# Layer 3 of a four-layer network: its gates spread once, and the open half of its channel mix normed, turned and queued in another order

## The chip, the core and the metric

One core of a Trainium2 chip runs the whole network in one launch. The metric is the time of one execution on the device in microseconds (us). The engines are TensorE (PE), VectorE (DVE), ScalarE (ACT), GpSimd (POOL) and SyncE (SP), which issues the DMAs.

## The reference

Four layers, each a modulated norm, an attention, a gated residual, a second modulated norm, a feed-forward part and a gated residual, over 16 sequences of 256 tokens with 128 channels. The change lies in layer 3, whose feed-forward part is a channel mix of each token with the one ahead of it:

```python
sa, ca, ga, sb, cb, gb = (mod[:, 0], mod[:, 1], mod[:, 2], mod[:, 3], mod[:, 4], mod[:, 5])
...
h = _layernorm(x, axis=-1) * (1 + ca) + sa
x = x + ga * _L3_attn_ref(h, L3_attn_W_qkv, L3_attn_b_qkv, L3_attn_W_out, L3_attn_b_out)
h = _layernorm(x, axis=-1) * (1 + cb) + sb
x = x + gb * _L3_ffn_ref(h, L3_ffn_W_r, L3_ffn_W_k, L3_ffn_W_v, L3_ffn_mu_r, L3_ffn_mu_k)
...
x_prev = jnp.concatenate([jnp.zeros((B, 1, C), x.dtype), x[:, :-1, :]], axis=1)
xr = mu_r * x + (1.0 - mu_r) * x_prev
xk = mu_k * x + (1.0 - mu_k) * x_prev
r = jax.nn.sigmoid(jnp.einsum('btc,dc->btd', xr, W_r))
k = jnp.einsum('btc,dc->btd', xk, W_k)
k_act = jnp.square(jax.nn.relu(k))
out = r * jnp.einsum('btc,dc->btd', k_act, W_v)
```

## The kernel before

The residual `X` stays on the chip as 32 tiles of 128 tokens, worked in 8 chunks of four tiles. Each engine runs its own list of instructions in order and meets the others at semaphores; the order is written out by hand, stage by stage, and a stage can carry the end of the stage ahead (`tail`) and the start of the next (`Guest`).

**Gates.** `Modulation.sync` (L353) stores a layer's two gates to HBM and spreads the first half (the attention's gate, 128 channels) over all partitions into `GA[:, :, 0:128]`, a DMA of 1024 KB; `second_gates` (L361) later spreads the other half into `GA[:, :, 128:256]`. For layer 3 the first is issued during layer 2's experts and the second in layer 3's attention (L2840). Layer 3's attention doesn't read `GA`: its gate is `GT`, made by `vector_shifts`. The mix reads the second half: POOL multiplies W_v with it into `GWV` (L3022 to L3026, behind `ld_gf`).

**Layer 3's attention** (`layer3_attention`, L2472) runs 64 units in a loop over t, 4 units to a group, 16 groups. A group's queries and keys are split in three on POOL (`Parts.gpsimd`, L1841 to L1849), sent to HBM by SP in 12 DMAs (`Parts.out`, L1863) and fetched again stacked in 2 (`Parts.back`, L1872). SP goes group by group: send g, then fetch g-1. After fetching group 5 it waits for `gated`, spreads the second gates (L362) and loads the mix's weights (L2841), and goes on with sending group 7. PE waits for the fetched group at its first unit (`wait_back`). At t = 42 the mix starts as a guest, with chunks 0 to 3; the residual of chunk c gets the attention's output in a piece `y` (four transposes, L2623, and an add on DVE, L2723), of chunks 4 to 7 only at the end.

**The mix** (`layer3_mix`, L2880). A chunk goes through: statistics on DVE (L176, L179), the reciprocal deviation on POOL (L184, L186), the norm on DVE (L231, `normed`), four transposes on PE (L242, `turn`, piece "ln"), shift and scale on ACT (`modulated_tiles`), keys on PE (two matmuls of 512 columns), relu and square on ACT, gates on PE (eight of 128 columns), sigmoid on ACT, values on PE (four), and on DVE a multiply and an add to `X` (`vector_add`, L2958, L2960); SP stores the chunk. Chunks 0 to 3 run beside the attention. Chunks 4 to 7 run after it and are open to the end; `steps(t)` sets their order:

```python
def steps(t):

    return [(4 + t - late, p) for late, p in ((1, "ln"), (2, "val"), (-1, "y"), (1, "key"), (1, "gate")) if 0 <= t - late < 4]
```

Of the kernel before, what the change touches and what calls it, by code (L numbers as in the profile page):

```python
# [58 lines left out]
class Guest:  # L59
# [13 lines left out]
    x_ready: Callable = None  # L73
    bank: Callable = None
# [7 lines left out]
def program(nc, dr, out, stages=STAGES):  # L82
    ctx = ExitStack()
    with ctx:
# [110 lines left out]
        class Norm:  # L195
# [27 lines left out]
            def normed(self, e, c, i0=0, i1=4):  # L223
                if i0 == 0:
                    e.wait_ge(rstd_made, self.c0 + c + 1)
                    if c or self.last:
                        s = self.slots["ln", c - 1] if c else self.last.slots["ln", 7]
                        e.wait_ge(s.full, s.n)
                k0 = self.slot(c)
                for i in range(i0, i1):  # L230
                    t = e.tensor_scalar(XN[:, i, :], X[:, self.tiles(c)[i], :], mv[:, k0 + i, 0:1], rs[:, k0 + i:k0 + i + 1],  # L231
                                        ALU.subtract, ALU.mult)
                if i1 == 4:
                    t.then_inc(normed_made, 1)

# [22 lines left out]
            def modulated_tiles(self, e, c, dst):  # L258

                s = self.slots["ln", c]  # L260
                e.wait_ge(s.full, s.n)
                for i, tile in enumerate(self.tiles(c)):
# [38 lines left out]
        class Modulation:  # L301
# [52 lines left out]
            def sync(self, e):  # L354

                e.wait_ge(gates_made, self.k + 1)
                e.dma_start(dr["gates"], self.gr[0:16, :]).then_inc(st_gates, 16)
                e.wait_ge(st_gates, 16 * (self.k + 1))
                e.dma_start(GA[:, :, 0:128], dr["gates"][:, 0:128].partition_broadcast(128)).then_inc(ld_ga, 16)
# [2111 lines left out]
        def layer3_attention():  # L2471
# [11 lines left out]
            bias_scaled, q_out = sem("bias_scaled3"), sem("q_out3")  # L2483
# [235 lines left out]
            def vector_y(e, c):  # L2719
                s = slots["y", c]  # L2720
                bk = empty(e, s)
                xs = X[:, 8 * (c % 4):8 * (c % 4) + 8, :].rearrange("p (i h) c -> p i h c", h=2)[:, :, c // 4, :]
                e.tensor_tensor(xs, xs, bk[:, :].rearrange("p (i c) -> p i c", i=4), ALU.add).then_inc(s.free, 1)  # L2723
# [123 lines left out]
            own_end = Guest(4, lambda i: take("y", 4 + i, ring=BK[5:8]), lambda e, i: tensor_y(e, 4 + i), lambda e, i: vector_y(e, 4 + i),  # L2847
                            lambda e, i: None, lambda e, i: None, nothing)
            _, guest = yield start, own_end

            def x_ready(e, c):
                s = slots["y", c]
                e.wait_ge(s.free, s.n)

# [9 lines left out]
            guest.x_ready, guest.mem_free, guest.bank = x_ready, mem_free, bank  # L2864
# [15 lines left out]
        def layer3_mix():  # L2880
# [3 lines left out]

            own, own_g = Own(sem("mix_v")), Own(sem("mix_g"))
# [9 lines left out]
            gated_weights, mixed = sem("gated_weights"), sem("mixed")  # L2895
            r0 = residuals[0]
# [12 lines left out]
            def steps(t):  # L2909

                return [(4 + t - late, p) for late, p in ((1, "ln"), (2, "val"), (-1, "y"), (1, "key"), (1, "gate")) if 0 <= t - late < 4]

            def take(c, p, bank):
                if p in ("ln", "key", "gate", "val"):
                    slots[p, c] = bank()

            def tensor_piece(e, c, p):
                if p == "ln":
# [43 lines left out]
            def scalar_piece(e, c, p):  # L2962
                if p == "ln":
                    norm.modulated_tiles(e, c, lambda i: HP[c % 4][:, i, 1:129])
# [48 lines left out]
            def gpsimd_hosted(e, i):  # L3013
# [18 lines left out]
            def tensor(e):  # L3032
                tail.tensor(e, 0)
                start.mem_free(e)
                for t in range(6):
                    for c, p in steps(t):
                        if p == "y":
                            tail.tensor(e, c - 4)
                        else:
                            tensor_piece(e, c, p)  # L3040

            def vector(e):
                tail.vector(e, 0)
                vector_stats(e, 4)
                for t in range(6):
                    if t == 0:
                        tail.vector(e, 1)
                    if t < 4:
                        norm.normed(e, 4 + t)
                    if t >= 2:  # L3050
                        vector_add(e, 2 + t)
                    if 0 < t < 3:
                        tail.vector(e, t + 1)
                    if t < 3:
                        vector_stats(e, 5 + t)

            def scalar(e):
                for t in range(6):
                    for c, p in steps(t):
                        scalar_piece(e, c, p)  # L3060

            def gpsimd(e):
                for c in range(4, 8):
# [11 lines left out]
            tail.take(0)  # L3075
            for t in range(6):
                for c, p in steps(t):
                    if p == "y":
                        tail.take(c - 4)
                    else:  # L3080
                        take(c, p, lambda: next(ring).use())
# [170 lines left out]
```

## Time and profile before

| What | us |
|---|---|
| three timed runs: median (lowest to highest) | 2943.94 (2940.37 to 2947.51) |
| the profiled execution's own time | 2945.17 |
| its span in the trace | 2943.2 |
| PE busy in the span | 2781.4 (95%) |
| DVE, ACT, POOL busy | 2119.8, 1699.4, 1042.9 |

The profiled execution lies 1.2 us over the median; 2.0 us of its time lie outside the span. Rows of a timeline give a start and a duration from the span's start; in brackets stands how long the engine had been idle ahead of it, and what ended that. Neighbouring instructions of one line are merged, and their number is given behind an x. PE's durations are modelled and can overlap the next row.

### The profile page before, as it was taken

What the parts mean: (1) busy time and instruction counts of PE and PEld (TensorE: products, weight loads), DVE (VectorE), ACT (ScalarE), POOL (GpSimd) and SP (SyncE); (2) the same over time, 40 slices, a digit from 0 to 9 for tenths busy, and PEclk for the clock granted to TensorE, in tenths of its full rate; (3) what the DMA queues carried; (4) which work ended last, traced back from release to release, by engine and by line L of the source; (5) the groups of instructions that cost most, each with busy time, mean ns of one, the idle gap of its engine ahead of it and who ended that gap; (6) DMA issues with size and microseconds to landing.
All of it is one profiled execution on the core that took longest, in us unless ns stands there. A gap on an engine that the chain in (4) does not pass through costs nothing.

```text
span 2943.2 us, 68984 instructions
## 1 busy us (share of the span) xinstructions
PE 2781.4 (95%) x25484; PEld 1872.1 (64%) x25484; DVE 2119.8 (72%) x5800; ACT 1699.4 (58%) x4109; POOL 1042.9 (35%) x1420
## 2 busy tenths in 40 slices
PE   6999999989999999999999799999989988998897
PEld 2666666666666656666666455577767765666675
DVE  6988888855666566666666599746678886887674
ACT  3888888873333377777776477634325544333665
POOL 6888888821000011111111355312243330114441
PEclk9999999999999999999999899999989999999999
DMA  3111111132000011111111555200045442345750
GB/s 106 26 25 26 30 31 31 31 83 92 15 1 1 1 36 31 31 31 30 31 31 32 145 148 146 77 1 16 1 121 139 127 126 60 70 91 142 198 172 26
DMA packets 194060, 188.01 MB, mean 64 GB/s; under 512 B 14544, under 2 KB 170256, under 8 KB 192960
## 3 DMA queue, kind: packets, MB, share of 16 engines
q1 hardware_dynamic: 193728, 183.61, 24.6%
q8 instruction: 205, 3.36, 0.5%
q14 instruction: 127, 1.04, 0.1%
HBM read 130.24 MB, written 53.31 MB: 62 GB/s over the span
## 4 chain that ended last, share of the span: by engine, by line
PE 75%; DVE 10%; ACT 6%; issue 3%; POOL 2%; SPq 2%; DMA 1%; DVEq 0%; ACTq 0%; POOLq 0%
PE pb L160 68%; ACT big L941 4%; PE pb L637 3%; ACT big L157 2%; DVE big L2182 2%; DVE big L811 2%; PE pb L570 1%; SPq L1863 1%; PE pb L2153 1%; DMA big<-parts 1%; DVE big L231 1%; DVE big L2673 1%; PE pb L242 1%; DVE big L721 0%; DVE big L794 0%
## 5 line engine op out<-in xcount | busy, mean ns | idle before, releaser
L160 PE MATMUL pb<-big 64*128 64x256 bf16 (+12 forms) x20300 | 2522.1, 330 | 100.1 <-DVE big L2182 37.3
L160 PEld LDWEIGHTS pb<-big 128*128 128x128 f32 (+5 forms) x20300 | 1571.5, 145 | 851.1 <-issue 506.2
L157 ACT ACTIVATE big<-pb 128x512 f32<-128x512 f32 (+7 forms) x1444 | 828.3, 623 | 552.5 <-PE pb L160 313.1
L157 ACT ACTIVATE big<-pb,big 128x512 f32<-128x512 f32 (+2 forms) x536 | 315.5, 616 | 550.4 <-PE pb L160 484.3
L2182 DVE TENSOR_REDUCE big<-pb 128x4 f32<-128x1024 f32 (+1 forms) x256 | 278.4, 1087 | 81.7 <-PE pb L160 77.1
L171 POOL TENSOR_TENSOR big<-big 128x128 f32<-128x128 f32 x192 | 84.9, 456 | 654.6 <-DVE big L168 654.6
L941 ACT ACTIVATE big<-big 128x256 f32<-128x256 f32 x512 | 253.9, 498 | 68.0 <-DVE big L816 66.9
L941 ACT ACTIVATE big<-pb,big 128x128 f32<-128x128 f32 (+1 forms) x512 | 256.7, 526 | 62.3 <-DVE big L796 62.1
L811 DVE CUSTOM_DVE_ANT_0 big<-pb,big 128x256 f32<-128x256 f32 x512 | 186.6, 421 | 99.3 <-PE pb L160 99.3
L1537 DVE SCALAR_TENSOR_TENSOR big<-pb,big 128x128 f32<-128x128 f32 x512 | 144.1, 344 | 138.2 <-PE pb L160 137.4
L1020 POOL TENSOR_TENSOR big<-big 128x512 f32<-128x512 f32 x128 | 160.1, 1279 | 229.5 <-DMA big<-recip 229.3
L1515 DVE SCALAR_TENSOR_TENSOR big<-pb,big 128x512 f32<-128x512 f32 x200 | 148.5, 749 | 90.8 <-PE pb L160 60.6
L184 POOL TENSOR_SCALAR big<-big 128x4 f32<-128x4 f32 (+1 forms) x104 | 27.1, 260 | 507.6 <-DVE big L179 507.6
L637 PEld LDWEIGHTS pb<-big 64*128 64x128 f32 x3584 | 144.9, 139 | 76.4 <-ACT big L941 59.8
L637 PE MATMUL pb<-big 64*128 64x64 f32 x3584 | 157.0, 224 | 26.6 <-ACT big L941 25.5
L994 POOL TENSOR_TENSOR big<-big 128x32 f32<-128x32 f32 x32 | 174.1, 5441 | 2.7
L721 DVE TENSOR_TENSOR big<-pb,big 128x512 f32<-128x512 f32 x256 | 163.8, 680 | 12.8 <-PE pb L160 10.3
L878 DVE COPY big<-pb 128x384 f32<-128x384 f32 (+1 forms) x256 | 156.9, 613 | 2.0 <-PE pb L637 1.8
L985 POOL TENSOR_TENSOR big<-big 128x256 f32<-128x256 f32 x128 | 83.7, 654 | 83.7 <-DVE big L721 80.5
L570 PEld LDWEIGHTS pb<-big 128*128 128x128 f32 x512 | 64.0, 143 | 75.2 <-issue 65.4
L941 ACT ACTIVATION_READ_ACCUMULATOR big<-pb,big 128x1 f32 x512 | 111.4, 218 | 0.0
L231 DVE TENSOR_SCALAR big<-big 128x128 f32<-128x128 f32 x256 | 97.6, 435 | 14.6 <-POOL big L186 11.6
(145 smaller groups left out, 2192.2 us busy)
## 6 DMA issues: line engine op xcount, KB each, us to landing
big<-parts SPq DMA_DIRECT2D x96, 512.0 KB, 4.1
parts<-big SPq DMA_DIRECT2D x384, 96.0 KB, 2.4
big<-recip SPq DMA_DIRECT2D x64, 512.0 KB, 6.8
big<-comb SPq DMA_DIRECT2D x32, 512.0 KB, 8.3
parts<-big SPq DMA_DIRECT2D x192, 64.0 KB, 2.1
big<-gates SPq DMA_DIRECT2D x8, 1024.0 KB, 6.4
big<-in_wf SPq DMA_DIRECT2D x1, 3072.0 KB, 14.8
big<-scratch SPq DMA_DIRECT2D x1, 3072.0 KB, 17.3
```

What stands on the lines that cost most here:

```text
L157: return e.activation(o, i, f, bias=bias, scale=scale)
L160: return e.matmul(o, l, r_, start=start, stop=stop, skip_group_check=True)
L637: t = e.transpose(banks[2 * (p % 2) + half][:, 64 * at:64 * at + 64], PS[p % 2][rows, i, 128 * blk:128 * blk + 128], IDF[rows, rows])
L721: t = e.tensor_tensor(h3(D), h3(bk), TAB[:, 2 * qk + kk, tile, :].unsqueeze(1).to_broadcast([128, 8, 64]), ALU.mult)
L811: t = e.tensor_tensor_reduce(ps[:, i, x], banks[2 * (p % 2) + i][:, x], U[:, 2 * j + i, 128 - 128 * qt:384 - 128 * qt], 1.0, -3.0e38, ALU. ...
L878: e.tensor_copy(*turned_out(t - 1, 0)).then_inc(even_out, 1)
L941: t = e.activation(ps, banks[2 * s + i][:, at:at + w] if causal else ps, ACT.Exp, bias=NM[s][:, m:m + 1], scale=rstd_q(b)[:, qt, h:h + 1] ...
L994: e.tensor_tensor(half, half, HALF, ALU.pow).then_inc(rms_made, 1)
L1020: e.tensor_tensor(OT[k % 6], OT[k % 6], R[:, 2 * i:2 * i + 2, :], ALU.mult).then_inc(chunk_scaled, 1)
L1515: e.scalar_tensor_tensor(out=H[n % hn], in0=bk[:, :], scalar=B2[:, nf * u + f:nf * u + f + 1], in1=sg, op0=ALU.add, op1=ALU.mult).then_inc ...
L1537: x = e.scalar_tensor_tensor(out=ACC[s][:, i, :], in0=bk[:, 128 * i:128 * i + 128], scalar=CMB[s][:, E * i + u:E * i + u + 1], in1=ACC[s][ ...
L2182: e.tensor_reduce(m[:, :, 0:n, jj], two[:, :, 0:width].rearrange("p e (q x) -> p e q x", q=n), AXX, ALU.max, negate=True).then_inc(maxed, 1)
```

## The change

The gates: for layer 3 alone, `Modulation.sync` spreads the second half, into the place of the first; `second_gates(e, 3)` is gone, and POOL waits for `ld_ga` and reads the columns 0 to 127. The open half of the mix: chunk 4's `y`, statistics, deviation, norm, turn and shift are done in two halves of two tiles, with a PSUM bank for each; the adds of chunk 3 move behind chunk 5's statistics; `steps` becomes a list in which the next chunk's turn stands between a chunk's keys and its gates.

```diff
+                of = slice(128, 256) if self.k == 3 else slice(0, 128)
+                e.dma_start(GA[:, :, 0:128], dr["gates"][:, of].partition_broadcast(128)).then_inc(ld_ga, 16)
...
                     if g == 6:
                         e.wait_ge(gated, 96)
-                        second_gates(e, 3)
                         e.dma_start(WF[:, 0:dr["wf3"].shape[1]], dr["wf3"]).then_inc(ld_wf, 16)
...
-            own_end = Guest(4, lambda i: take("y", 4 + i, ring=BK[5:8]), lambda e, i: tensor_y(e, 4 + i), lambda e, i: vector_y(e, 4 + i),
+            own_end = Guest(4, lambda i: take("y", 4 + i), lambda e, i: tensor_y(e, 4 + i),
+                            lambda e, i, *half: vector_y(e, 4 + i, *half), lambda e, i: None, lambda e, i: None, nothing)
...
-                return [(c, p) for c in range(4) for p, at in pieces if 6 * c + at == i]
+                return [(c, p) for c in range(4) for p, at in pieces if 6 * c + at + (c == 3 and p == "val") == i]
...
+            steps = [(4, "y"), (5, "y"), (4, "ln"), (4, "key"), (5, "ln"), (6, "y"), (4, "gate"), (4, "val"), (7, "y")]
+            for c in range(5, 8):
+                steps += [(c, "key")] + [(c + 1, "ln")] * (c < 7) + [(c, "gate"), (c, "val")]
...
+            def tensor_first(e):
+
+                for key, i0, normed, n in (("half", 0, half_normed, 1), ("ln", 2, normed_made, norm.c0 + 5)):
+                    s = slots[key, 4]
+                    e.wait_ge(normed, n)
+                    bk = fill(e, s)
+                    for i in range(i0, i0 + 2):
+                        t = e.transpose(bk[:, 128 * i:128 * i + 128], XN[:, i, :], IDF)
+                    t.then_inc(s.full, 1)
...
+                    if c == 4:
+                        norm.modulated_tiles(e, c, lambda i: HP[c % 4][:, i, 1:129], 0, 2, "half")
+                    norm.modulated_tiles(e, c, lambda i: HP[c % 4][:, i, 1:129], 2 * (c == 4))
...
-                    if p == "val":
+                    if p == "val" and c < 3:
                         vector_add(e, c)
...
-                    e.wait_ge(ld_gf, 64)
-                    e.tensor_tensor(GWV[:, q, :], WV.unsqueeze(1).to_broadcast([128, 4, 128]), GA[:, q, 128:256],
+                    e.wait_ge(ld_ga, 64)
+                    e.tensor_tensor(GWV[:, q, :], WV.unsqueeze(1).to_broadcast([128, 4, 128]), GA[:, q, 0:128],
...
             def vector(e):
...
+                k0 = norm.slot(4)
+                tail.vector(e, 0, 0, 2)
+                start.half_ready(e)
+                stats_vector(e, own, [X[:, i, :] for i in by_places(4)[:2]], k0, half_mean)
+                tail.vector(e, 0, 2, 4)
+                start.x_ready(e, 4)
+                norm.stats(e, 4, 2, 4)
+                tail.vector(e, 1)
+                e.wait_ge(half_rstd, 1)
+                s = slots["ln", 3]
+                e.wait_ge(s.full, s.n)
+                norm.normed(e, 4, 0, 2, half_normed)
+                e.wait_ge(rstd_made, norm.c0 + 5)
+                norm.normed(e, 4, 2, 4)
+                vector_stats(e, 5)
+                vector_add(e, 3)
+                norm.normed(e, 5)
+                tail.vector(e, 2)
+                vector_stats(e, 6)
+                tail.vector(e, 3)
+                norm.normed(e, 6)
+                vector_stats(e, 7)
+                vector_add(e, 4)
+                norm.normed(e, 7)
+                for c in range(5, 8):
+                    vector_add(e, c)
...
+                e.wait_ge(half_mean, 1)
+                rstd_gpsimd(e, own_g, 2, norm.slot(4), half_rstd)
+                e.wait_ge(mean_made, norm.c0 + 5)
+                rstd_gpsimd(e, own_g, 2, norm.slot(4) + 2, rstd_made)
+                for c in range(5, 8):
```

SP's issues in layer 3's attention, from the fetch of group 5 on. Before:

```order
L1872 DMA big<-parts 128x2048 x2
L362 DMA big<-gates 128x16x128
L2841 DMA big<-in_wf 128x386
L1863 DMA parts<-big 64x3x256 x8
L1863 DMA parts<-big 64x2x256 x4
```

And with the change, from the same fetch on:

```order
L1878 DMA big<-parts 128x2048 x2
L2847 DMA big<-in_wf 128x386
L1869 DMA parts<-big 64x3x256 x8
L1869 DMA parts<-big 64x2x256 x4
L1878 DMA big<-parts 128x2048 x2
```

The spread of 128x16x128 is gone, and the weights' load stands behind the fetch; nothing else of SP's list moves (in layer 2's experts the spread that stays has the same shape).

DVE where the attention ends; the two `L2706` are the outputs of its last two blocks of queries, `L2723` is a `y`, and `L2958`, `L2960` are chunk 3's multiply and add. Before:

```order
L2706 SCALAR_TENSOR_TENSOR big<-pb,big 128x16x8
L2958 TENSOR_TENSOR big<-big,pb 128x512
L2960 TENSOR_TENSOR big<-big 128x4x128
L2706 SCALAR_TENSOR_TENSOR big<-pb,big 128x16x8
L2723 TENSOR_TENSOR big<-big,pb 128x4x128
L176 BN_STATS big<-big 128x6 x4
L179 BN_AGGR big<-big 128x2 x4
L2723 TENSOR_TENSOR big<-big,pb 128x4x128
L231 TENSOR_SCALAR big<-big 128x128 x4
L176 BN_STATS big<-big 128x6 x4
L179 BN_AGGR big<-big 128x2 x4
L231 TENSOR_SCALAR big<-big 128x128 x4
```

And with the change, where `L2712`, `L2729`, `L177`, `L180`, `L233` and `L2985` are the former `L2706`, `L2723`, `L176`, `L179`, `L231` and `L2958`:

```order
L2712 SCALAR_TENSOR_TENSOR big<-pb,big 128x16x8 x2
L2729 TENSOR_TENSOR big<-big,pb 128x2x128
L177 BN_STATS big<-big 128x6 x2
L180 BN_AGGR big<-big 128x2 x2
L2729 TENSOR_TENSOR big<-big,pb 128x2x128
L177 BN_STATS big<-big 128x6 x2
L180 BN_AGGR big<-big 128x2 x2
L2729 TENSOR_TENSOR big<-big,pb 128x4x128
L233 TENSOR_SCALAR big<-big 128x128 x4
L177 BN_STATS big<-big 128x6 x4
L180 BN_AGGR big<-big 128x2 x4
L2985 TENSOR_TENSOR big<-big,pb 128x512
```

Chunk 3's multiply and add are now below chunk 5's statistics, and `y`, statistics and deviation of chunk 4 come in pairs of tiles.

PE in the same place, from chunk 3's values on; `L2623` is a `y`, `L242` a turn, 128x512 the keys, and 128x128 x8 the gates. Before:

```order
L160 MATMUL pb<-big 128x128 x5
L2623 MATMUL pb<-big 128x128 x8
L242 MATMUL pb<-big 128x128 x4
L2623 MATMUL pb<-big 128x128 x4
L160 MATMUL pb<-big 128x512 x2
L160 MATMUL pb<-big 128x128 x8
L242 MATMUL pb<-big 128x128 x4
L160 MATMUL pb<-big 128x128 x4
L2623 MATMUL pb<-big 128x128 x4
L160 MATMUL pb<-big 128x512 x2
L160 MATMUL pb<-big 128x128 x8
```

And with the change, where `L2629` is a `y`, `L2939` chunk 4's turn in halves, `L246` a turn, and x12 the gates with the values behind them:

```order
L161 MATMUL pb<-big 128x128 x5
L2629 MATMUL pb<-big 128x128 x8
L2939 MATMUL pb<-big 128x128 x4
L161 MATMUL pb<-big 128x512 x2
L246 MATMUL pb<-big 128x128 x4
L2629 MATMUL pb<-big 128x128 x4
L161 MATMUL pb<-big 128x128 x12
L2629 MATMUL pb<-big 128x128 x4
L161 MATMUL pb<-big 128x512 x2
L246 MATMUL pb<-big 128x128 x4
L161 MATMUL pb<-big 128x128 x12
```

The turn of the next chunk stands behind the keys and ahead of the gates, and within the first x5 the last block's output projection is now ahead of the four values.

## Rows read from the trace of the kernel before

**Rows 1.** windows: stretch, length, busy us by engine, granted clock, DMA

```profile
2768.30:2771.60 3.30, 3.30 (x40) 2.61 (x37) 0.89 (x1) 1.79 (x3) 0.00 (x0) 0.50 0.40 92
2905.50:2912.40 6.90, 1.06 (x8) 0.86 (x8) 5.08 (x18) 0.00 (x0) 1.26 (x2) 0.94 0.13 38
2911.70:2918.40 6.70, 5.18 (x12) 3.08 (x13) 4.84 (x24) 1.50 (x4) 1.46 (x3) 0.50 0.01 2
2918.50:2940.00 21.50, 18.69 (x125) 14.89 (x123) 8.88 (x25) 11.48 (x24) 2.30 (x3) 1.00 0.13 37
```

**Rows 2.** timeline of PE in layer 3's attention: start, us, instructions, idle before

```profile
2767.31 2.92 PE L160 MATMUL pb<-big 64*128 64x512 bf16 x58 [3.75 <-DMA big<-parts]
...
2770.43 2.64 PE L160 MATMUL pb<-big 128*128 128x256 f32 x30
...
2774.37 2.07 PE L160 MATMUL pb<-big 64*128 64x512 bf16 x58 [0.47 <-DVE big L2673]
...
2781.28 2.02 PE L160 MATMUL pb<-big 128*128 128x256 f32 x30
```

**Rows 3.** timeline of SP in the same stretch, each piece one or more DMA issues

```profile
2747.00 0.43 SPq L362 DMA_DIRECT2D big<-gates  x1
2747.48 3.82 SPq L2841 DMA_DIRECT2D big<-in_wf  x1
2751.40 9.47 SPq L1863 DMA_DIRECT2D parts<-big  x12
2760.97 1.03 SPq L1872 DMA_DIRECT2D big<-parts  x2
```

**Rows 4.** timeline of SP in layer 1, the load behind its own spread of gates

```profile
1034.70 1.74 SPq L1039 DMA_DIRECT2D big<-in_c  x1
```

**Rows 5.** timeline of SP in layer 1, two loads behind a pair of return copies

```profile
1720.81 0.81 SPq L1872 DMA_DIRECT2D big<-parts  x2
1721.66 0.43 SPq L2428 DMA_DIRECT2D big<-in_wa  x1
```

**Rows 6.** timeline of POOL, the first split of the group that SP sends next

```profile
2747.07 0.61 POOL L1841 CAST big<-big 128x512 bf16<-128x512 f32 x1 [1.49 <-DVE big L2687]
```

**Rows 7.** timeline of DVE from the last head to the end

```profile
2906.67 0.34 DVE L2706 SCALAR_TENSOR_TENSOR big<-pb,big 128x128 f32<-128x128 f32 x1
2907.83 0.69 DVE L2723 TENSOR_TENSOR big<-big,pb 128x512 f32<-128x512 f32 x1 [0.81 <-PE pb L2623]
2908.55 0.87 DVE L176 BATCH_NORM_STATS2 big<-big 128x6 f32<-128x128 f32 x4
2909.46 0.38 DVE L179 BATCH_NORM_AGGREGATE big<-big 128x2 f32<-128x6 f32 x4
...
2911.31 1.11 DVE L231 TENSOR_SCALAR big<-big 128x128 f32<-128x128 f32 x4 [0.90 <-POOL big L186]
...
2939.83 0.69 DVE L2960 TENSOR_TENSOR big<-big 128x512 f32<-128x512 f32 x1
```

**Rows 8.** timeline of ACT in the same stretch

```profile
2904.37 0.28 ACT L157 ACTIVATE big<-pb 128x128 f32<-128x128 f32 x1 [0.76 <-PE pb L2654]
2913.63 1.50 ACT L157 ACTIVATE big<-pb,big 128x128 f32<-128x128 f32 x4 [8.99 <-PE pb L242]
...
2924.66 0.60 ACT L157 ACTIVATE big<-pb 128x512 f32<-128x512 f32 x1 [2.08 <-PE pb L160]
```

**Rows 9.** timeline of PE in the same stretch

```profile
2915.19 5.37 PE L160 MATMUL pb<-big 128*128 128x512 f32 x20 [0.74 <-ACT big L157]
...
2922.64 3.77 PE L160 MATMUL pb<-big 128*128 128x512 f32 x20 [0.32 <-ACT big L157]
2926.25 0.60 PE L242 MATMUL pb<-big 128*128 128x128 f32 x4
2926.68 1.06 PE L160 MATMUL pb<-big 128*128 128x128 f32 x8
...
2934.34 4.66 PE L160 MATMUL pb<-big 128*128 128x512 f32 x28 [0.75 <-ACT big L157]
```

More of the change, by code:

```diff
@@ L73 @@
     x_ready: Callable = None
+    half_ready: Callable = None
     bank: Callable = None
@@ L221, in rstd, with normed @@
                 rstd_gpsimd(e, self.og, 4, self.slot(c), rstd_made)
-            def normed(self, e, c, i0=0, i1=4):
-                if i0 == 0:
+            def normed(self, e, c, i0=0, i1=4, half=None):
+                if i0 == 0 and not half:
                     e.wait_ge(rstd_made, self.c0 + c + 1)
@@ L234, in normed @@
                     t.then_inc(normed_made, 1)
+                elif half:
+                    t.then_inc(half, 1)
             def turn(self, e, c):
@@ L256, in modulated, with modulated_tiles @@
                 t.then_inc(s.free, 1)
-            def modulated_tiles(self, e, c, dst):
-                s = self.slots["ln", c]
+            def modulated_tiles(self, e, c, dst, i0=0, i1=4, key="ln"):
+                s = self.slots[key, c]
                 e.wait_ge(s.full, s.n)
-                for i, tile in enumerate(self.tiles(c)):
+                for i, tile in list(enumerate(self.tiles(c)))[i0:i1]:
                     b, d = tile // 2, dst(i)
@@ L2717, in vector_hosted, with vector_y @@
                     vector_piece(e, g, p)
-            def vector_y(e, c):
+            def vector_y(e, c, i0=0, i1=4):
                 s = slots["y", c]
                 bk = empty(e, s)
-                xs = X[:, 8 * (c % 4):8 * (c % 4) + 8, :].rearrange("p (i h) c -> p i h c", h=2)[:, :, c // 4, :]
-                e.tensor_tensor(xs, xs, bk[:, :].rearrange("p (i c) -> p i c", i=4), ALU.add).then_inc(s.free, 1)
+                xs = X[:, 8 * (c % 4):8 * (c % 4) + 8, :].rearrange("p (i h) c -> p i h c", h=2)[:, i0:i1, c // 4, :]
+                t = e.tensor_tensor(xs, xs, bk[:, :].rearrange("p (i c) -> p i c", i=4)[:, i0:i1, :], ALU.add)
+                t.then_inc(s.free if i1 == 4 else half_added, 1)
             def vector(e):
@@ L2895, in layer3_mix @@
             gated_weights, mixed = sem("gated_weights"), sem("mixed")
+            half_mean, half_rstd, half_normed = (sem(f"half_{n}") for n in ("mean", "rstd", "normed"))
             r0 = residuals[0]
@@ L3032, in tensor @@
             def tensor(e):
[L3033 to L3040, printed above, removed]
-            def vector(e):
[L3043 to L3055, printed above, removed]
+                for n, (c, p) in enumerate(steps):
+                    if n == 2:
+                        start.mem_free(e)
+                    if p == "y":
+                        tail.tensor(e, c - 4)
+                    else:
+                        tensor_piece(e, c, p)
@@ L3057, in scalar @@
             def scalar(e):
-                for t in range(6):
-                    for c, p in steps(t):
-                        scalar_piece(e, c, p)
+                for c, p in steps:
+                    scalar_piece(e, c, p)
             def gpsimd(e):
-                for c in range(4, 8):
+                e.wait_ge(half_mean, 1)
+                rstd_gpsimd(e, own_g, 2, norm.slot(4), half_rstd)
+                e.wait_ge(mean_made, norm.c0 + 5)
+                rstd_gpsimd(e, own_g, 2, norm.slot(4) + 2, rstd_made)
@@ L3074, in layer3_mix @@
             tail, _ = yield start, None
[L3075 to L3081, printed above, removed]
+            for c, p in steps:
+                if p == "y":
+                    tail.take(c - 4)
+                else:
+                    take(c, p, lambda: next(ring).use())
             yield Stage(tensor, vector, scalar, gpsimd, sync)
```

17 lines of the change are left out of this document (9 added, 8 removed).

## The prediction

> **What bounds the kernel now.** I read the windows first, for the stretches in which PE is not at full clock; then the timelines of PE and SP where layer 3's attention stands still, and of all engines from its end to the last store. Ahead of that the change touches only the columns that one spread reads.
>
> In the attention PE stands idle for 3.75 us until a fetched group lands, and resumes at 2767.31 [rows 2]. That fetch was issued at 2760.97, 6.34 us ahead; SP reached it late: it spread the gates (0.43 us), needed 3.82 us to issue the small load of the mix's weights, and then sent the next group in 9.47 us [rows 3]. Behind PE's pause the granted clock is 0.50 (1.2 of 2.4 GHz) in a stretch of 3.3 us in which PE is busy throughout [rows 1].
>
> At the end the path runs through all engines in turn. From the last block's output on DVE to the first exposed norm it takes 4.6 us (2906.67 to 2911.31) [rows 7], to the first keys 8.5 us (2915.19) [rows 9]. PE is busy for 1.06 of the 6.9 us ahead of 2912.4, and the clock is 0.50 in the 6.7 us from 2911.7 on; after that it is 1.00 [rows 1]. From chunk 5's keys to chunk 7's pass 11.70 us, 5.85 us a chunk [rows 9]: keys and gates 3.61 us (2922.64 to 2926.25), then the next chunk's turn, then ACT's shift of 1.50 us [rows 8], for which the next keys wait while PE has only the values to do.
>
> A measurement of this kernel can tell about 0.2% (5.9 us) from no change.
>
> **The change, part by part.**
>
> *The spread removed.* SP saves its 0.43 us for certain. The question is whether the weights' issue of 3.82 us was slow because of it. Two rows decide: in layer 1 the tiny load behind the spread of gates took 1.74 us [rows 4], and a load right behind the two fetches took 0.43 us [rows 5]. So I take 0.43 us for the load behind the fetch; bounds 0.43 and 3.82. SP is then free for the next group at about 2747.5; its first split is done on POOL at 2747.68 [rows 6], so the 12 sends start at 2747.75 in place of 2751.40. They took 9.47 us [rows 3]; the spread's transfer is no longer among theirs, and I take 9 us. The fetch is issued at 2756.8 and, at the same 6.34 us, usable at 2763.1. PE arrives at 2763.56 (2767.31 less 3.75): the stall goes, 3.7 us. With it goes the low clock behind it: the x58 took 2.92 us against 2.07, the x30 2.64 against 2.02 [rows 2], some 1.5 us together. That is 5.2 us at best. What is late next is SP itself, whose sends and fetch come to 10.5 us a group (9.47 and 1.03), about as long as PE takes for its four units (2770.43 to 2781.28, 10.85 us with the low clock at their head); of the 5.2 us I let 0.4 go there: **4.8 us** (bounds 0.5, if the load is slow anyway, and 5.2). The spread that stays has the same size and place, a stage ahead of POOL's need: nothing. Nothing behind the attention runs by a time of its own, so I let the gain come through to the end.
>
> *Chunk 3's values.* On PE the last block's output projection now goes ahead of the four values. It waits for ACT's copy, done at 2904.65 [rows 8]; the output on DVE, 0.34 us, then runs beside the values. Projection and values take PE some 1.1 us (the values alone 1.06 us busy, with their last one's way through the array [rows 9]), so it comes to chunk 4's `y` at 2905.8. Before, DVE's add began 0.82 us behind the output that released the transposes (2907.01 to 2907.83); without the wait on DVE I take 0.7. The add begins at 2906.5 in place of 2907.83: 1.3 us earlier, since the output no longer stands behind the multiply and add of chunk 3 [rows 7].
>
> *The halves.* An add of 512 columns takes 0.69 us and an operation of 128 columns 0.34 [rows 7], so by the line between them one of 256 takes 0.46. DVE then does: `y` 0.46, two statistics 0.44 and two aggregates 0.19, each with 0.04 between, and the same again: 2908.8; chunk 5's `y`, 0.69: 2909.5; the first half of the norm, 0.56 (a half of 1.11): 2910.0. From the aggregates' end to the norm pass 1.47 us through POOL (2909.84 to 2911.31); a half on POOL I price like a whole. The second half may start at 2910.3 and ends at 2910.8 in place of 2912.4. From there two turns and two shifts are left: before, four of each took 2.71 us (2912.42 to 2915.13) [rows 7, 8]; I take 1.4. Keys of chunk 4 at 2912.3 in place of 2915.19: **2.9 us**, of which the halves are 1.5.
>
> The row of 512 columns against that of 128 shows 0.22 us of fixed time in each DVE instruction, so halving the `y` costs 0.23 us. The Trainium skill, in VectorE: DVE Perf Modes, section "The TRN2 errata", speaks against such halving: every instruction pays a fixed latency, and tiles of at least 512 elements are its remedy; its 120 cycles at 0.96 GHz would make the extra `y` cost 0.125 us (an estimate from that page), and the sum 0.1 us more. By that rule the split loses throughput; the trace agrees on the fixed cost, not on the loss, as DVE is not full here.
>
> *The turn between keys and gates.* Chunk 5's norm is next on DVE: statistics and aggregates of chunk 5 end at 2912.1, chunk 3's multiply and add (1.4 us) cover most of POOL's 1.47, and the norm ends at 2914.7. PE, at full clock done with chunk 4's keys at 2914.1 (a half of 3.61), waits 0.7 us, turns (0.43), does chunk 6's `y` (as long as a turn), the gates 1.8, the values 0.95 and chunk 7's `y`, and is at chunk 5's keys at 2918.9; the shift of that chunk (relu 0.60, a square as wide, 1.50 [rows 8]) has long run beside it. Before that was 2922.64. From then on PE goes without a gap: 3.61, 0.43 and 0.95 are 4.99 us a chunk against 5.85, twice: 1.7 us. DVE's part of a chunk (norm, `y`, statistics, multiply and add, 4.4 us by the same rows) fits. From chunk 7's keys to the end nothing changes [rows 7, 9]. At full clock the mix gains 3.7 and 1.7, **5.4 us**.
>
> *The clock.* PE still has a lull, from 2906.9 to 2912.3, with four turns in it: shorter than the one that was followed by 6.7 us of low clock, longer than the pause that was followed by 3.3 us [rows 1, 2]. A microsecond of PE's work at half clock costs 0.5 us; 4 us cost 2.0, of which the wait of 0.7 for the norm hides some 0.6. That leaves **4.0 us** (bounds 2.6, with 6.7 us at low clock, and 5.4).
>
> *Others.* SP's store of chunk 3 goes out later and holds up no other store. POOL has two instructions more, in its idle time; were it busy, the second half of the norm would wait for it, and the keys with it. DVE's first half stands behind two more waits, for its own add and for POOL; only what is listed stands behind them.
>
> **Sum.** 4.8 + 4.0 = 8.8 us off 2945.17 us of the profiled execution: 2936.4. It lies 1.2 us over the median of the runs shown, against which 8.8 us give 2935.1. I forecast **2935.2 us**.
>
> **Rivals.**
> 1. *The load is slow without the spread as well*: SP's queue is full of the fetches' packets, and the 3.82 us stay. For it: rows 4 and 5 come from another layer, where other transfers are under way. Against it: there, too, only the issue behind a spread is slow. The stall goes down by 0.5 us only; with the mix's 4.0: 2943.94 - 4.5 = 2939.4.
> 2. *The turn waits for the norm*: PE, in order, stands behind its keys until the next norm is there, and gates and values stand behind it. Each chunk then gives back what it gains, and of the mix only the earlier `y`, 1.4 us, is left: 2943.94 - 6.2 = 2937.7. For it: DVE, POOL and PE form a ring in the open half. Against it: my walk has 0.7 us of such waiting for chunk 5 and none to speak of behind.
> 3. *Slower: the clock stays down through the open half.* PE's work from chunk 4's keys on is four chunks of 4.99 us; at 1.2 GHz throughout it is 40 us, and the end comes at about 2953.7 in place of 2940.5, with the attention's gain still 8.4 us late: 2952.3. It decides from about 18 us of low clock more than I take, nearly the whole stretch. For it: the clock stayed down for 3 us of busy keys before [rows 1, 9]. Against it: behind 2918.5 it is 1.00 with PE busy 18.69 of 21.5 us, and the new order is denser. The Trainium skill (TensorE: Matmul & The Clock Gate, "What's actually happening") has the throttled clock as the default state, which activity releases; by that rule a stretch as busy as this one gets its clock back, and the trace agrees: 1.00 behind 2918.5.
> 4. *The change doesn't reach the path*: the stall moves to the next group's fetch, and the halves wait for each other: 1.5 us in all, 2942.4.
>
> **Numbers.** The forecast (7 to 10.6 us off) 0.62; rival 1 0.15; rival 2 0.11; rival 3 0.04; rival 4 0.08. The range takes in the forecast's own bounds, 2933.3 (5.2 and 5.4 off the median) to rival 1's 2939.4, and a microsecond or two by which the median of a few runs moves: 2931.0 to 2940.5; what is left out is rivals 3 and 4 and a part of what is beside all of them. Faster by over 0.2% means under 2938.05: the forecast nearly whole, half of rival 2, little of rival 1: 0.67. Slower by over 0.2%: rival 3 and an unseen cause, 0.06. Same: 0.27.
>
> **What would show it.** Right: SP's load of the weights at under 1 us, no stall of PE of over 1 us for a fetch at the seventh group, granted clock 1.00 there; the first exposed keys some 7.5 us earlier in the span than 2915.19; the last three chunks' keys 5 us apart. Wrong: a load of 3 us or more (rival 1), PE idle behind the keys (rival 2), 0.50 in the windows beyond 10 us of the open half (rival 3).

## The result and the profile after

| What | before | after |
|---|---|---|
| median of ten runs (lowest to highest), us | 2945.87 (2940.37 to 2951.80) | 2939.98 (2935.30 to 2941.32) |
| the profiled execution's own time, us | 2945.17 | 2937.82 |
| its span, us | 2943.2 | 2936.0 |
| layer 3's attention in the trace, us | 228.64 | 224.92 |
| the open half of the mix in the trace, us | 36.52 | 31.71 |

The ratio of the runs is 0.9979 (95% interval 0.9970 to 0.9987): 6.2 us faster, between 3.8 and 8.8, where 8.8 were forecast. That is just over the 0.2% that a measurement of this kernel can tell from no change.

The two last lines of the table are the measure of most of what follows. The attention is counted from SP's first send of layer 3 (2675.36 before, 2676.68 after) to PE's turn of the last block of queries (L2654 before at 2904.00, L2660 after at 2901.60), the open half from there to the end of the last add on DVE (2940.52 and 2933.31). Counting so leaves out the layers ahead, whose end differs between executions of one text: over the eleven traces of this study the first send lies between 2672.32 and 2680.20. The stages got 3.72 and 4.81 us shorter, 8.53 together; this trace's layer 3 began 1.32 us later, and the spans differ by 7.2.

SP from group 5's fetch on (timeline of SP; before: [rows 3]):

```profile
2746.40 1.03 SPq L1878 DMA_DIRECT2D big<-parts  x2
2747.47 0.43 SPq L2847 DMA_DIRECT2D big<-in_wf  x1
2748.01 10.17 SPq L1869 DMA_DIRECT2D parts<-big  x12
2758.28 1.04 SPq L1878 DMA_DIRECT2D big<-parts  x2
2759.41 8.79 SPq L1869 DMA_DIRECT2D parts<-big  x12
```

The load of the weights takes 0.43 us in place of 3.82. But the twelve sends behind it take 10.17 us, not 9, though POOL had made the last of their splits by 2750.10. The fetch leaves at 2758.28 and PE, for the same group as in [rows 2], starts 6.19 us later (timeline of PE; in brackets the idle time ahead):

```profile
2720.29 2.07 PE L161 MATMUL pb<-big 64*128 64x512 bf16 x58 [2.51 <-DMA big<-parts]
...
2764.47 2.07 PE L161 MATMUL pb<-big 64*128 64x512 bf16 x58 [1.49 <-DMA big<-parts]
...
2766.63 2.02 PE L161 MATMUL pb<-big 128*128 128x256 f32 x30
```

The stall of 3.75 us has shrunk to 1.49 and is not gone; behind it the x58 takes 2.07 us, its time at full clock. There are other stalls for a fetch. The longest of them, the third group's, lies ahead of the spread and was there before too (3.42 us, against 2.51 in the first row above):

```profile
2719.26 2.76 PE L160 MATMUL pb<-big 64*128 64x512 bf16 x58 [3.42 <-DMA big<-parts]
```

The view of PE's waits over the attention sums them up (waiter, releaser: us in total, times, longest). Before:

```profile
PE pb L160 <- DMA big<-parts: 7.3, 3, 3.8
```

After:

```profile
PE pb L161 <- DMA big<-parts: 4.7, 4, 2.5
```

So PE waits some 2.7 us less for fetches (the single stalls add up to 7.35 and 4.67). Of this 0.9 us lies at the third group, which the change to the gates doesn't reach; from the seventh group on it is 3.9 us before and 2.2 in after. The windows of after (stretch, length, busy us by engine, granted clock, DMA; before: [rows 1]):

```profile
2760.00:2765.00 5.00, 3.51 (x71) 2.67 (x62) 2.71 (x7) 2.47 (x5) 1.70 (x5) 1.00 0.92 300
2827.80:2831.10 3.30, 3.12 (x34) 2.62 (x33) 1.86 (x5) 2.67 (x6) 2.89 (x5) 0.50 0.48 100
2903.50:2909.70 6.20, 1.90 (x14) 1.22 (x12) 5.30 (x24) 1.42 (x4) 2.08 (x5) 1.00 0.01 3
2909.70:2913.10 3.40, 3.26 (x4) 1.40 (x5) 2.12 (x6) 0.09 (x1) 1.09 (x2) 0.50 0.27 77
2913.20:2933.00 19.80, 18.51 (x129) 14.98 (x127) 10.93 (x34) 11.26 (x24) 2.52 (x4) 1.00 0.15 41
```

The half clock at the seventh group is gone, but one has come at 2827.8, where before had none. In the open half the low clock lasts 3.4 us in place of 6.8.

The end of the attention and the first exposed chunk, on DVE (before: [rows 7]):

```profile
2902.82 0.35 DVE L2712 SCALAR_TENSOR_TENSOR big<-pb,big 128x128 f32<-128x128 f32 x1 [1.02 <-PE pb L161]
2904.15 0.42 DVE L2729 TENSOR_TENSOR big<-big,pb 128x256 f32<-128x256 f32 x1 [0.98 <-PE pb L2629]
2904.61 0.49 DVE L177 BATCH_NORM_STATS2 big<-big 128x6 f32<-128x128 f32 x2
...
2905.30 0.39 DVE L2729 TENSOR_TENSOR big<-big,pb 128x256 f32<-128x256 f32 x1
...
2906.24 0.25 DVE L180 BATCH_NORM_AGGREGATE big<-big 128x2 f32<-128x6 f32 x2
2906.41 0.65 DVE L2729 TENSOR_TENSOR big<-big,pb 128x512 f32<-128x512 f32 x1
2906.98 1.27 DVE L233 TENSOR_SCALAR big<-big 128x128 f32<-128x128 f32 x4
...
2910.91 1.12 DVE L233 TENSOR_SCALAR big<-big 128x128 f32<-128x128 f32 x4 [0.17 <-POOL big L187]
```

On POOL, the power of a half (128x2) and of a whole chunk (128x4):

```profile
2905.79 0.72 POOL L187 TENSOR_TENSOR big<-big 128x2 f32<-128x2 f32 x1
...
2909.85 1.02 POOL L187 TENSOR_TENSOR big<-big 128x4 f32<-128x4 f32 x1
```

And on PE (before: [rows 9]):

```profile
2901.60 0.33 PE L2660 MATMUL pb<-big 128*128 128x128 f32 x1 [0.53 <-DVE big L1916]
...
2907.83 0.91 PE L2939 MATMUL pb<-big 128*128 128x128 f32 x4 [3.28 <-DVE big L233]
2909.84 3.59 PE L161 MATMUL pb<-big 128*128 128x512 f32 x4 [1.09 <-ACT big L158]
2913.26 0.60 PE L246 MATMUL pb<-big 128*128 128x128 f32 x4
...
2917.25 1.88 PE L161 MATMUL pb<-big 128*128 128x512 f32 x4
2919.22 0.66 PE L246 MATMUL pb<-big 128*128 128x128 f32 x4
...
2924.12 0.60 PE L246 MATMUL pb<-big 128*128 128x128 f32 x4
```

From the last block's turn (L2660) to the first exposed keys pass 8.24 us (2901.60 to 2909.84), against 11.19 before (2904.00 to 2915.19). Between two chunks' turns (L246) pass 4.90 us; before, keys stood 5.85 us apart. No gap stands ahead of a turn: the norm of the next chunk is never late here.

### The profile page after: what moved, and what is told of

Same layout as the page of the kernel before. It is cut to its first block, busy times and chain, and to the rows that moved or that the text cites. A ratio compares the mean times of both kernels' runs of the same rounds, so it can differ in the third digit from the quotient of the medians.

```text
span 2936.0 us, 68986 instructions
## 1 busy us (share of the span) xinstructions
PE 2779.8 (95%) x25484; PEld 1870.2 (64%) x25484; DVE 2121.7 (72%) x5801; ACT 1699.2 (58%) x4109; POOL 1042.3 (36%) x1422
## 3 DMA queue, kind: packets, MB, share of 16 engines
q14 instruction: 128, 1.04, 0.1%
## 4 chain that ended last, share of the span: by engine, by line
PE 76%; DVE 10%; ACT 6%; issue 3%; SPq 2%; POOL 2%; DMA 1%; DVEq 0%; ACTq 0%; POOLq 0%
PE pb L161 68%; ACT big L947 4%; PE pb L643 3%; ACT big L158 2%; DVE big L2188 2%; DVE big L817 2%; PE pb L576 1%; SPq L1869 1%; PE pb L2159 1%; DVE big L233 1%; PE pb L246 1%; DVE big L2679 1%; DMA big<-parts 1%; DVE big L727 1%; DVE big L800 0%
## 5 line engine op out<-in xcount | busy, mean ns | idle before, releaser
L185 POOL TENSOR_SCALAR big<-big 128x4 f32<-128x4 f32 (+2 forms) x105 | 27.1, 258 | 504.0 <-DVE big L180 503.9
L233 DVE TENSOR_SCALAR big<-big 128x128 f32<-128x128 f32 x256 | 97.3, 433 | 8.2 <-POOL big L187 8.1
```

## The experiments

The stage lengths as defined above, in us, from one trace of each kernel. "Low" is how long the clock was at 0.50 in the open half; the last column is the part of PE's waits for fetches from the seventh group on, behind the place of the spread.

| kernel | attention | open half | low | load's issue | PE's waits for fetches | from the seventh group on |
|---|---|---|---|---|---|---|
| before | 228.64 | 36.52 | 6.83 | 3.82 | 7.3 | 3.9 |
| after | 224.92 | 31.71 | 3.41 | 0.43 | 4.7 | 2.2 |
| gates_only | 225.53 | 36.46 | 6.83 | 0.43 | 3.6 | 0.4 |
| mix_only | 227.94 | 32.81 | 6.83 | 3.60 | 7.2 | 3.2 |
| swap | 230.16 | 36.74 | 10.24 | 0.43 | 8.2 | 4.0 |
| old_turn | 223.88 | 34.95 | 6.83 | 0.43 | 3.0 | none |
| no_halves | 225.14 | 34.00 | 6.83 | 0.43 | 4.2 | 0.4 |
| val_early | 222.01 | 33.83 | 6.83 | 0.43 | 3.3 | 1.0 |
| fetch_early | 219.96 | 31.71 | 3.41 | 0.59 | none | none |
| warm | 225.68 | 30.59 | 0 | 0.43 | 5.4 | 1.2 |
| early_warm | 220.76 | 30.58 | 0 | 1.62 | 1.0 | 1.0 |

### The two parts alone

gates_only is the kernel before with the one change of the gates:

```diff
+                of = slice(128, 256) if self.k == 3 else slice(0, 128)
+                e.dma_start(GA[:, :, 0:128], dr["gates"][:, of].partition_broadcast(128)).then_inc(ld_ga, 16)
...
-                        second_gates(e, 3)
```

> The kernel before with the change to the gates alone. Theory A (the load's slow issue and PE's stall come from the spread): SP issues the load in under 1 us, the stall of PE at the seventh group falls from 3.75 us to under 2, the attention from its first send to the last block's turn takes about 224.9 us as with the whole change (228.6 before), and the time falls by 3.5 to 5 us. Theory B (the attention got its 3.7 us by chance): under 1 us. The open half keeps its 36.5 us from the last block's turn to the last add.

Measured: 2944.47 us median of 12 runs against 2947.16 of 23 of before, ratio 0.9988 (0.9977 to 0.9998). Attention 225.53 (3.1 us less than before), open half 36.46 (as before). At the seventh group PE doesn't stall for the fetch.

mix_only is the changed kernel with the second spread put back:

```diff
-                of = slice(128, 256) if self.k == 3 else slice(0, 128)
-                e.dma_start(GA[:, :, 0:128], dr["gates"][:, of].partition_broadcast(128)).then_inc(ld_ga, 16)
+                e.dma_start(GA[:, :, 0:128], dr["gates"][:, 0:128].partition_broadcast(128)).then_inc(ld_ga, 16)
...
+                        second_gates(e, 3)
```

> The whole change but with the gates spread in two halves as before. If the two parts add: 4.0 to 5 us less than before, the open half 31.7 us from the last block's turn to the last add (36.5 before, 31.7 with the whole change), the attention 228.6 us with PE's stall of about 3.7 us. If the parts share a cause the two times saved don't add up to that of the whole change (about 5.9 us by the medians, 8.5 us by the two stages of the traces).

Measured: 2940.41 us median of 12 runs, ratio to the same runs of before 0.9978 (0.9968 to 0.9987). Attention 227.94, open half 32.81 (3.71 us less), with 6.83 us of low clock; 31.7 were expected, which after had with 3.41. The stall at the seventh group is 2.30 us where 3.7 were expected, and the x58 behind it takes its 2.07 us of full clock:

```profile
2764.56 2.07 PE L161 MATMUL pb<-big 64*128 64x512 bf16 x58 [2.30 <-DMA big<-parts]
```

What follows: each part acts in its own stage and leaves the other within 0.7 us of what it was, by the traces. By the runs the parts give 3.5 and 6.5 us and the whole 6.2; the intervals (0.6 to 6.8, 3.8 to 9.4 and 3.8 to 8.8) are too wide to say whether the parts add.

### Is the load slow because of the spread?

swap is the kernel before with the load issued ahead of the second spread:

```diff
-                        second_gates(e, 3)
                         e.dma_start(WF[:, 0:dr["wf3"].shape[1]], dr["wf3"]).then_inc(ld_wf, 16)
+                        second_gates(e, 3)
```

> The kernel before with the load of the mix's weights issued ahead of the spread of the gates. Theory A (the spread's many packets fill SP's queue and whatever is issued next waits): the load takes under 1 us, the first send behind the spread takes about 3 us more than its 0.6, and PE's stall stays at 3 to 4 us. Theory B (the load itself is slow behind two fetches): the load takes over 3 us again and the sends none of it.

SP in swap (timeline):

```profile
2750.48 1.03 SPq L1872 DMA_DIRECT2D big<-parts  x2
2751.55 0.43 SPq L2840 DMA_DIRECT2D big<-in_wf  x1
2752.03 0.43 SPq L362 DMA_DIRECT2D big<-gates  x1
2752.56 12.77 SPq L1863 DMA_DIRECT2D parts<-big  x12
2765.43 1.03 SPq L1872 DMA_DIRECT2D big<-parts  x2
```

and PE behind that fetch:

```profile
2770.58 2.07 PE L160 MATMUL pb<-big 64*128 64x512 bf16 x58 [3.05 <-DMA big<-parts]
```

What follows: behind the fetch the load takes 0.43 us, so it was the spread that made it slow, and rival 1 falls. The wait has only moved: the sends now stand behind the spread and take 12.77 us. Spread, load and twelve sends together are 13.72 us before (0.43, 3.82, 9.47), 13.63 in swap and 13.36 in mix_only. Without the spread, load and sends are 10.60 in after (0.43 and 10.17) and 8.76 to 9.41 in the five other kernels without it that keep the order of the sends. The spread costs SP's queue some 3 to 5 us in either order, and PE stalls for the fetch in either order; here, too, no low clock follows the stall. The one run took 2949.27 us; attention 230.16.

### The open half's three edits, one at a time

old_turn puts the next chunk's turn behind the gates again:

```diff
-            steps = [(4, "y"), (5, "y"), (4, "ln"), (4, "key"), (5, "ln"), (6, "y"), (4, "gate"), (4, "val"), (7, "y")]
+            steps = [(4, "y"), (5, "y"), (4, "ln"), (4, "key"), (4, "gate"), (5, "ln"), (6, "y"), (4, "val"), (7, "y")]
...
-                steps += [(c, "key")] + [(c + 1, "ln")] * (c < 7) + [(c, "gate"), (c, "val")]
+                steps += [(c, "key"), (c, "gate")] + [(c + 1, "ln")] * (c < 7) + [(c, "val")]
```

> The whole change, but the next chunk's turn stands behind the gates again, ahead of the values. If the turn's place is what shortens a chunk: from chunk 5's keys to chunk 7's 11.6 us (11.70 before, 9.7 with the change) and the open half about 33.5 us from the last block's turn to the last add in place of 31.7. If not, the open half stays within 0.3 us of 31.7.

PE in old_turn:

```profile
2919.22 3.77 PE L161 MATMUL pb<-big 128*128 128x512 f32 x20
...
2925.07 3.77 PE L161 MATMUL pb<-big 128*128 128x512 f32 x20 [0.75 <-ACT big L158]
```

The keys are 5.85 us apart again, with a gap of 0.75 us in which PE waits for ACT's shift [rows 9]. The open half is 34.95 us, against 32.81 in mix_only, which has as much low clock: the turn's place is worth 2.1 us. The run: 2941.9 us.

no_halves keeps the order and does chunk 4 in one piece (statistics, deviation, norm, turn, shift):

```diff
-                    if c == 4:
-                        norm.modulated_tiles(e, c, lambda i: HP[c % 4][:, i, 1:129], 0, 2, "half")
-                    norm.modulated_tiles(e, c, lambda i: HP[c % 4][:, i, 1:129], 2 * (c == 4))
+                    norm.modulated_tiles(e, c, lambda i: HP[c % 4][:, i, 1:129])
...
+                tail.vector(e, 0)
+                vector_stats(e, 4)
                 tail.vector(e, 1)
+                norm.normed(e, 4)
```

> The whole change, but chunk 4 in one piece again (one add, four statistics, one deviation, one norm, one turn). By the prediction's walk the halves bring the first exposed keys 1.2 to 1.5 us earlier, so from the last block's turn to these keys 9.4 to 9.8 us in place of 8.24, and the open half 33 us in place of 31.7 at the same granted clock. If the halves only pay fixed costs: 8.3 us or less.

```profile
2911.02 3.78 PE L161 MATMUL pb<-big 128*128 128x512 f32 x4 [1.60 <-ACT big L158]
```

These first exposed keys begin 9.75 us behind the last block's turn (2901.27), against 8.24 with halves: 1.5 us. The open half is 34.00, 1.2 us over mix_only's at the same low clock. The run: 2939.77 us.

val_early puts chunk 3's values, multiply and add back:

```diff
-                return [(c, p) for c in range(4) for p, at in pieces if 6 * c + at + (c == 3 and p == "val") == i]
+                return [(c, p) for c in range(4) for p, at in pieces if 6 * c + at == i]
...
-                    if p == "val" and c < 3:
+                    if p == "val":
...
-                vector_add(e, 3)
```

> The whole change, but chunk 3's values and its multiply and add at their place before. By the prediction's walk chunk 4's first add comes 1.3 us later: from the last block's turn to the first exposed keys 9.5 us in place of 8.24. If DVE's order there doesn't matter: 8.2 us.

```profile
2906.78 3.78 PE L161 MATMUL pb<-big 128*128 128x512 f32 x4 [0.90 <-ACT big L158]
```

The first exposed keys begin 9.50 us behind the last block's turn (2897.28): the later values are worth 1.3 us there, and 1.0 us of the open half (33.83 against 32.81). Its attention was the shortest of the six kernels without the spread and with the old order of sends (222.01, the others 223.88 to 225.68). Nothing in this edit reaches SP's groups, so a difference of 2 or 3 us between two attentions of single traces is not to be read as a cause. The run: 2936.75 us.

One at a time the three edits come to 4.4 us of the open half (2.14, 1.19 and 1.02), all together to 3.71 at the same low clock: each figure is good to some tenths only, or the edits overlap.

### Is the stall that stays SP's order?

fetch_early is the changed kernel with the fetch of group g-1 issued behind the first four of group g's twelve sends, in place of behind all twelve:

```diff
                 for g in range(3, 16):
-                    parts.out(e, g)
+                    parts.out(e, g, 0, 1)
                     parts.back(e, g - 1)
+                    parts.out(e, g, 1, 3)
```

> The whole change, and in layer 3's attention SP issues the fetch of the group ahead behind the first 4 of a group's 12 sends, not behind all. Theory A (PE's stalls that are left, 2.5 to 4 us at the third group and 0.3 to 1.5 us at later ones, come from the fetch's place in SP's queue): the stall at the third group falls under 1 us, the low clock behind it goes, and the attention takes 218 to 221 us from its first send to the last block's turn in place of 223.9 to 225.5. Theory B (SP's or the transfers' throughput sets the pace): the stalls move to later groups and the attention stays within 1.5 us of 224.8.

SP in fetch_early:

```profile
2744.95 3.01 SPq L1869 DMA_DIRECT2D parts<-big  x4
2748.05 1.03 SPq L1878 DMA_DIRECT2D big<-parts  x2
2749.18 9.00 SPq L1869 DMA_DIRECT2D parts<-big  x12
2758.28 1.04 SPq L1878 DMA_DIRECT2D big<-parts  x2
```

(the x12 are eight sends of one group and four of the next) and PE's waits over its attention:

```profile
PE pb L161 <- DVE big L2679: 9.5, 16, 1.5
PE pb L161 <- ACT big L158: 4.5, 6, 1.5
PE pb L2660 <- DVE big L1916: 2.7, 2, 2.1
PE pb L246 <- ACT big L158: 1.6, 3, 0.6
```

No wait for a fetch is left. The attention is 219.96 us, 4.96 less than after's, where the waits for fetches were 4.7 us. Over half of these (2.51) is the stall at the third group, which the kernel before has as well. Measured: 2930.49 us median of 6 runs (2927.84 to 2933.97) against 2946.88 of 11 of before, ratio 0.9944 (0.9929 to 0.9959). This beats both kernels: what was left in the attention was the fetch's place in SP's queue.

### Does the low clock in the open half cost anything?

warm is the changed kernel with 17 matmuls of no use, on a bank that nobody reads, in PE's lull ahead of the mix:

```diff
                     t.then_inc(s.full, 1)
+                busy(e, 4)
+
+            def busy(e, n):
+                for i in range(n):
+                    mm(e, banks[4][:, 0:128], IDF, IDF, True, True)
...
                         start.mem_free(e)
+                        busy(e, 13)
```

> The whole change, and PE does 13 matmuls of 128 columns ahead of chunk 4's turn and 4 behind it, into a bank that nobody reads, while it would wait. If the low clock costs what the traces of the whole change and of the mix alone differ by (31.71 us with 3.4 us at low clock, 32.81 with 6.8): granted clock 1.00 throughout the open half and about 30.6 us from the last block's turn to the last add. If they hold up the turn: 31.7 or more.

Windows of warm, the lull, the first keys, the rest:

```profile
2904.00:2908.00 4.00, 3.11 (x26) 2.73 (x25) 1.27 (x5) 1.21 (x4) 0.00 (x0) 1.00 0.00 0
2908.00:2912.00 4.00, 3.63 (x31) 3.20 (x29) 3.79 (x16) 0.16 (x1) 1.91 (x4) 1.00 0.01 4
2912.00:2936.00 24.00, 21.81 (x142) 16.86 (x142) 14.76 (x48) 12.61 (x28) 3.78 (x6) 1.00 0.16 45
```

and the turn behind the first exposed keys:

```profile
2915.82 0.66 PE L246 MATMUL pb<-big 128*128 128x128 f32 x4 [0.44 <-DVE big L233]
```

The clock is 1.00 throughout, and the open half 30.59 us: 1.1 less than after's 31.71, which had 3.4 us of low clock, as that is 1.1 less than mix_only's 32.81 with 6.8. At full clock the norm of chunk 5 is late for its turn by 0.44 us, which at half clock the keys hide. The run: 2940.43 us, with layer 3 begun at 2679.66, 3 us later than after's.

early_warm has the edits of fetch_early and warm together:

> Both edits at once: the return fetch issued behind the first four of the group's twelve sends, and 17 matmuls of no use (13 and 4) in TensorE's lull ahead of the mix. Theory (the two gains lie in different stages and add): layer 3's attention takes 219 to 222 us as with the early fetch alone (219.96), no stall for a fetched tile over 0.5 us; the granted clock is 1.00 from the last block's turn to the end, the mix takes 30.6 us instead of 31.71; the time is some 1 us below the early fetch's 2930.5, about 2929.4. Rival: the matmuls of no use delay the last values' turn, the mix takes 32 us or more at full clock, and the time is 2931 or above.

Measured: 2933.21 us median of 5 runs (2928.59 to 2933.76) against 2944.56 of 9 of before, ratio 0.9959 (0.9945 to 0.9973). By the trace the lengths of the stages are as expected (220.76 and 30.58, clock 1.00) but for one stall of 1.01 us for a fetch, where none of over 0.5 was expected:

```profile
2798.15 2.07 PE L161 MATMUL pb<-big 64*128 64x512 bf16 x58 [1.01 <-DMA big<-parts]
```

The time is not as expected (2929.4). The ratio's interval overlaps that of fetch_early, so the 1.1 us of the warm-up is not seen in the runs, and early_warm is not shown to be better than fetch_early. SP in its trace:

```profile
2744.35 1.62 SPq L2848 DMA_DIRECT2D big<-in_wf  x1
2746.07 2.54 SPq L1869 DMA_DIRECT2D parts<-big  x4
2748.72 2.42 SPq L1878 DMA_DIRECT2D big<-parts  x2
```

## Why the prediction came out as it did

- *The spread removed* (4.8 us forecast, 3.7 measured in after's trace). That the load is fast without the spread held (0.43 us in all six kernels without it that keep the order of SP's sends), and swap shows the cause. In after's trace the twelve sends took 10.17 us where "I take 9 us" stood, the fetch left at 2758.28 and not at 2756.8, and 1.49 us of the stall stayed. That is the chance of this trace: in the five others of the six the same sends took 8.33 to 8.98 us, and the stall at the seventh group is 0.18 us in warm and none in the rest. From the seventh group on PE waits 3.2 to 4.0 us for fetches in the three traces with the spread and 0 to 2.2 in the six, 3.7 and 0.9 in the mean: some 2.9 us, where the stall less SP's lateness had been taken at 3.3.
- *The low clock behind the stall* (1.5 us of the 4.8) is the term that failed. At its place it went as forecast: the x58 takes 2.07 us and the x30 2.02. The attention as a whole did not get it: the clock was low for 13.65 us before (6.83, 3.41 and 3.41) and for 13.65 after (10.24 and 3.41); the stretch at the seventh group went, one at 2827.8 came. Nor does it belong to the spread: in mix_only and swap, which have the spread, the x58 takes 2.07 us behind stalls of 2.30 and 3.05, and over the attention the clock is low for 13.65 and 17.07 us; in the six kernels without the spread it is 10.24 to 17.07. Of the 3.7 us between the traces of before and after some 2.7 are waits for fetches, 0.9 of them at the third group, ahead of the spread; the other 1.0 us stays open.
- *What is late next is SP itself* (0.4 us). The mechanism was right, its price too small: without the spread 0.9 us of waits are left from the seventh group on, in the mean of the six traces. The prediction set SP's 10.5 us a group against PE's 10.85, which had low clock in them; at full clock PE takes 10.23 (in the trace of before from the x58 at 2784.60 to the one at 2794.83), so that SP is the slower of the two there. It also left out the stall at the third group, 3.42 us before. fetch_early shows that the fetch's place among the sends was worth 5 us, about half of it at that stall. The attentions of the six kernels without the spread and with the old order of sends are 222.01 to 225.68 us, those of the three with the spread 227.94 to 230.16: the groups lie apart, but single traces of a group differ by up to 3.7 us, as much as the gain read from one pair.
- *Chunk 3's values* (1.3 forecast; val_early 1.3 at the keys). The `y` begins 2.55 us behind the last block's turn; the walk had it at 2.50 (2906.5 less 2904.00).
- *The halves* (1.5 forecast; no_halves 1.5). The pieces differ and cancel: `y` in halves takes 0.42 and 0.39 us where 0.46 was taken, a pair of statistics 0.49 for 0.44, a pair of aggregates 0.25 for 0.19, and POOL's power of a half 0.72 us where it was priced like a whole one, 1.02 to 1.04. Keys 2.9 us earlier were forecast, 2.95 came. Halving the `y` costs 0.81 less 0.69, 0.12 us, not the 0.23 of the line between two rows. The Trainium skill's fixed latency (VectorE: DVE Perf Modes, "The TRN2 errata"), 0.125 us by the estimate that was made from it, was the better price. Its remedy, long tiles, would have spared DVE these 0.12 us; but DVE waits here, and shorter pieces brought the keys forward.
- *The turn between keys and gates* (2.5 us: 5.4 at full clock less the keys' 2.9; old_turn 2.1). A chunk's period of 4.99 us was forecast and 4.90 came. At full clock the wait of 0.7 us for chunk 5's norm is 0.44 in warm, and none at half clock. Rival 2, a turn that waits for every norm, does not occur: no later turn waits.
- *The clock* (4 us of low clock taken; 3.4 in after, 6.8 in mix_only, whose open half has the same instructions). With it the open half was to gain 4.0, within 2.6 and 5.4; it gained 4.81, 3.71 and, at full clock, 5.93. 3.4 us of low clock cost 1.1 us. Rival 3, a clock that stays down, falls: it is 1.00 from 2913.2 on.
- *The sum* (8.8; by the traces 8.5; by the runs 6.2). The attention gave 1.1 us less and the open half 0.8 more than forecast, so that the traces' sum is nearly right by luck, for two misses that cancel. The median of the runs, 2939.98, lies 4.8 us above the 2935.2 forecast, inside the range by 0.5: 1.9 of it because before came to 2945.87 in ten runs against 2943.94 in three, 2.9 because the gain is smaller. The time lies nearer to rival 1 (2939.4) and rival 2 (2937.7) than to the forecast, so that it does not tell them apart; the traces do. The runs' interval reaches down to 3.8 us. One part of the difference to the traces is seen: the open half of a single trace can have 3.4 or 6.8 us of low clock, and after's had the shorter. Whether that explains all of it stays open; the layers ahead differ by up to 8 us between traces, which no edit here touched on purpose. Rival 4 had a grain of truth in after's trace: part of the stall stayed, and two later fetches came 0.32 and 0.35 us late, where before had one, by 0.18.
- *The signs.* The load's 0.43 us, the clock of 1.00 at the seventh group and the keys 4.90 us apart came as named. Two did not: after's stall at the seventh group is 1.49 us and not under 1, and the first exposed keys begin 5.35 us earlier in the span (2909.84) and not 7.5; without the later begin of layer 3 it is 6.67.

## What to carry to other kernels

Where a stall ends on a transfer, look at what stands ahead of its issue in the same queue: taking one large DMA out brought PE's waits behind it from 3.2 to 4.0 us down to 0 to 2.2, and issuing the awaited fetch eight sends earlier took 5 us from the attention without another instruction. A price from one row should carry the scatter of the same rows elsewhere, above all where the engine behind it has no slack, and so should a result read from one trace: the same twelve sends took 10.17 us in after and 8.33 to 8.98 in five other kernels. On a path that goes through several engines in turn, half-sized pieces and another order of the same instructions were worth 1 to 2 us each, and could be forecast from rows to some tenths.

## What was not expected of the hardware

- A large spread does not slow its own issue (0.43 us) but the next ones on its queue, by some 3 to 5 us in sum: one small load (3.82 us) or twelve sends (12.77 us). Without any spread issues can be slow too: in early_warm the same load took 1.62 us and a pair of fetches 2.42 against 1.03.
- The same instructions in the same order had 3.41 us of low clock in one trace (after) and 6.83 in another (mix_only). What decides between them was not found.
- In after the clock fell to 0.50 at 2827.8 behind a pause of PE of 2.11 us; in the trace of before a pause of 2.15 us in the same place was not followed by one.
